# A hub sort on Trainium2: bitonic merges to 32, 64 and 128 in place of odd-even merges with copied ends

**Trace summary.** The page is one execution under the profiler, slowest core; times in us unless marked ns, Lnnn a source line. Parts: engine busy times, 40 slices in busy tenths (PEclk is TensorE's granted clock), DMA queues, the critical chain, the costliest instruction groups (busy, mean ns, idle before and its releaser), DMA issues. The chain is left out here.

```text
span 1404.5 us, 32415 instructions
## 1 busy us (share of the span) xinstructions
PE 1206.0 (86%) x12833; PEld 879.5 (63%) x12833; DVE 1138.2 (81%) x2092; ACT 935.9 (67%) x1691; POOL 735.5 (52%) x988
## 2 busy tenths in 40 slices
PE   5979998999999889899988989899989997877441
PEld 4757776777676676667666767667666574554320
DVE  3441589987999789998889889989999889979950
ACT  1787778885878677777758668676778578524210
POOL 0563354443578546786276555874366554605025
PEclk9988999999999999999999999999999998888655
DMA  4455443644164533445334434426244321411000
GB/s 141 130 164 183 151 146 117 220 134 150 60 189 129 163 114 120 130 135 145 107 109 143 147 97 142 133 87 219 64 158 139 110 79 46 138 51 41 2 8 15
DMA packets 119032, 167.08 MB, mean 119 GB/s; under 512 B 58816, under 2 KB 59472, under 8 KB 118864
## 3 DMA queue, kind: packets, MB, share of 16 engines
q1 hardware_dynamic: 103168, 117.72, 28.6%
q0 software_dynamic: 14336, 46.42, 8.7%
q10 hardware_dynamic: 1360, 0.74, 0.2%
HBM read 114.25 MB, written 50.59 MB: 117 GB/s over the span
## 5 line engine op out<-in xcount | busy, mean ns | idle before, releaser
L535 PE MATMUL psL<-H0A,AT 128*128 128x65 f32 x2048 | 259.5, 285 | 14.2 <-issue 6.4
L535 PEld LDWEIGHTS psL<-H0A,AT 128*128 128x128 f32 x2048 | 250.3, 201 | 25.2 <-issue 21.4
L1471 POOL DMA_INDIRECT rows<-VR,IDX x128 | 166.6, 1302 | 85.6 <-ACT JUNK L851 43.9
L1241 DVE TENSOR_TENSOR HUB<-HUB 128x1472 f32<-128x1472 f32 (+6 forms) x224 | 186.3, 832 | 21.9 <-ACT HUB L953 18.4
L1242 DVE TENSOR_TENSOR HUB<-HUB 128x1472 f32<-128x1472 f32 (+6 forms) x224 | 186.6, 833 | 0.0
L546 PE MATMUL psT<-UM,NEIT 128*128 128x512 f16 (+3 forms) x1024 | 162.5, 305 | 24.6 <-ACT VR L819 13.0
L638 PE MATMUL psG<-OHB,HL 128*64 128x384 f16 (+5 forms) x2048 | 173.7, 321 | 11.2 <-DVE OHB L1176 6.4
L845 ACT ACTIVATE VR<-psT 128x512 f16<-128x512 f32 x256 | 147.7, 597 | 42.5 <-PE psT L574 32.4
L1512 POOL DMA_INDIRECT out<-FR x128 | 152.7, 1193 | 37.4 <-issue 37.0
L629 PE MATMUL psG<-OHB,HL 128*64 128x256 f16 (+1 forms) x2560 | 155.9, 281 | 7.3 <-DVE OHB L1161 6.7
L629 PEld LDWEIGHTS psG<-OHB,HL 128*64 128x64 f16 x2560 | 137.1, 117 | 21.5 <-DVE OHB L1161 9.6
(11 more groups left out here) (134 smaller groups left out, 2260.6 us busy)
## 6 DMA issues: line engine op xcount, KB each, us to landing
AT<-in_adjt SPq DMA_DIRECT2D x128, 512.0 KB, 4.9
RR<-rows SPq DMA_DIRECT2D x128, 288.0 KB, 3.0
FR<-rows SPq DMA_DIRECT2D x16, 272.0 KB, 5.2
X<-in_x SPq DMA_DIRECT2D x16, 256.0 KB, 3.7
h<-VR SPq DMA_DIRECT2D x16, 256.0 KB
rows<-VR,IDX POOLq DMA_INDIRECT x128, 4.2
out<-FR POOLq DMA_INDIRECT x128
CH<-in_ch ACTq DMA_DIRECT2D x1, 192.0 KB, 4.6
```

What stands on the lines that cost most here:

```text
L535: m = e.matmul(ps["L"][:, 65 * t:65 * t + 65], AT[:, n % RING, kk, t * P:t * P + P], H0A[:, T * b + 2 * kp + kk, :], start=(kp == kk == t ...
L1241: e.tensor_tensor(b0, a0, a1, ALU.max)
L1471: e.indirect_dma_start(row_d[:, :], bass.IndirectOffsetOnAxis(ap=IDX[:, gb % 2, t:t + 1], axis=0), VR[:, t, :].bitcast(I32), None).then_in ...
```

**Timings so far.**

| what | value |
|---|---|
| median of 3 runs | 1405.33 us (1402.8 to 1409.74) |
| the profiled execution, its own time | 1406.31 us |
| span in its trace | 1404.5 us |
| TensorE matmuls busy | 1206.0 us (86%) |
| VectorE busy | 1138.2 us (81%) |
| ScalarE busy | 935.9 us (67%) |
| GpSimd busy | 735.5 us (52%) |

**Computes.**

```python
h = jnp.maximum(_layernorm(x, axis=-1), 0.0)
x = x + _L0_gnn_ref(h, adj)              # weighted mean over neighbours
h = jnp.maximum(_layernorm(x, axis=-1), 0.0)
x = x + _L1_gnn_ref(h, adj, nodemask, W1, b1, W2, b2)
# in _L1_gnn_ref:
rem = neigh & (sk > 1) & (rank % sk == sk - 1) & mask[:, :, None]
rem = rem | jnp.swapaxes(rem, 1, 2)
nd = jnp.where(rem, 0.0, adj_) > 0
vals = jnp.where(nd[..., None], x[:, None, :, :], jnp.inf)
s = jnp.sort(vals, axis=2)
nv = nd.sum(2)
for tau, w in zip((0.25, 0.5, 0.75), (0.25, 0.5, 0.25)):
    pos = tau * jnp.maximum(nv - 1, 0)
    # v_lo, v_hi: s at floor(pos) and ceil(pos); frac: what pos has after the point
    agg = agg + w * (v_lo + frac * (v_hi - v_lo))
h = jax.nn.relu((x + agg) @ W1 + b1)
y = h @ W2 + b2                          # times the mask
```

**Change tried.** From size 32 on, the first stage of a merge reads the second run backwards (`prev[:, ::-1, ...]`), and the stages after it compare all pairs at distance k in blocks of 2k, with nothing left over. `MOVED` and `moved` count and copy only for the stages of size 16. All of `ORDER` is another list, of the same letters. Nothing else is changed.

```diff
 ORDER = (
-    "XnnnUUUMAAWAUMMAMRDDUUUAMDDDUDDDMDAAAMWDDDTDDDDMDDUUABRMUTUAABBBBWMMBBBNgrrUrrrrrrNMNsscsskcsUAsUsss"
+    "XnUUnnMMAUUAAWAMMURDMDDUAAUDDDDDUAADMWTDUDDDDDDDDMMUTBRUABBBBBBBrrrrrNrrrMMMNNUAAAssssssgckccMUssUsU"
...
+def halved(x, k):
+
+    v = x.rearrange("q (b h k) n -> q b h (k n)", h=2, k=k)
+    return v[:, :, 0, :], v[:, :, 1, :]
+
+
+def copies(size, p, k):
+    return size == 16 and k != p
...
-        MOVED = [sum(1 for _, p, k in HUB_STAGES[:i + 1] if k != p) for i in range(len(HUB_STAGES))]
+        MOVED = [sum(copies(*stage) for stage in HUB_STAGES[:i + 1]) for i in range(len(HUB_STAGES))]
...
                 size, p, k = HUB_STAGES[i]
-                if k == p:
+                if not copies(size, p, k):
                     return
...
                 src, dst = buffers(i)
-                b0, b1, _ = stage_views(dst, p, k)
                 if size > 16 and k == p:
                     prev, lanes, half = {32: (L16[0], 0, 44), 64: (L32[0], 0, 10), 128: (L64[1], 0, 2)}[size]
                     b0, b1 = dst[:, 0:p, :], dst[:, p:2 * p, :]
-                    a0, a1 = prev[:, :, half:2 * half], prev[:, :, 0:half]
+                    a0, a1 = prev[:, :, half:2 * half], prev[:, ::-1, 0:half]
+                elif size > 16:
+                    (a0, a1), (b0, b1) = halved(src, k), halved(dst, k)
                 else:
-                    a0, a1, _ = stage_views(src, p, k)
+                    (a0, a1, _), (b0, b1, _) = stage_views(src, p, k), stage_views(dst, p, k)
                 e.tensor_tensor(b0, a0, a1, ALU.max)
                 e.tensor_tensor(b1, a0, a1, ALU.min).then_inc(v_bat, 1)
```

More of the change, by code:

```diff
@@ new lines @@
+    "cASSSSssAWcSRMssscssccAhUDMMSSDDDSDMAWlRDDDDDDXDNDDNNDDDDTnUnnUUAAATghMBBMMBBBBBBUMrrrrrrrrsscksssWs"
+    "ccssUsAcUUssLsslccSSSSSsRAAcsscMDUMSSSDDUAALMDMDWRDDDDDDDDFNFFUDDDDDLLNFFFUMLLMFFFAAdWTTMdAmBBBBmBBB"
+    "LBLdrNdUUFffFFUhrgLLemmMrrrrrrAAAUkssssssssdmeddmccelsscsmdccmdssdFmmddetSSSSSeDRVVsDDMssKKKKKKDcUcc"
+    "vDMMAADKKDDDvmFFmUKKSSWUDDDSTDMeBBBLdAAdLUmRmBDDDDXNDddmTmerroWrrNddeFFFLLmmBBddBBrrrrgFmQFFmNessssn"
+    "ssQnAkessnsQsscccMMsLcQLUtQsscsddQsccQmmUAtQtQcFFdFASSSSSSSSmMdMUtLetGDLDmDDDRMtDDFFUddFQQtmmAtDDLLt"
@@ new lines @@
+    "tUAhFAeFlFMMLLMeFFFUTQUUJJWRDDDDJJDDBDNddDMDTAAtBBBLLJMAmrmdFdQQmFQdegQMBrFrmBBBQQtrrdUUrGrmmresssss"
+    "tetdLLUsdNNkcmcmssaMdAssQccssscSSSSmtRdtttFFFMtAsUWUsshcAdccmeQQtttttMMttttQQAAMlSfQSSSWQDDDLLDUUeRQ"
+    "QmQfDQdQmNQddDDDDDNDQQDDQQXQQFQFFmDLTEDDDDAEEmeeVVUNAndnEEEdBLnmmBTvMddMWBBBBBrrtmUmrKrBvgrrrrddEEEG"
+    "ekKsGKoUKmFKFFmsssLLeeddctssccMMSSESAAKQssssssssssccUccmKKEKKUamSSAcFRFFMUQtSQAtMDQQSSADLtDDDtMDDDDA"
+    "MWQQeLddtTUDDDDFFmFmDDDDDQUQLLRtdTAtBdmMgmAMtUQQBBBhUUtBBBBrrerrrMrlrrWkFeMFFLLssNssssFFFQAtJJsAtQsQ"
@@ new lines @@
+    "sssssNJLLUUssJJOOddQNtQcAmAmsceccccddccSmSSmSFSAFFQQdRdmmtQttMUMMDtDeSDttSSdDtdthteQQtDtAMWttRtltmDf"
+    "fDDDmNDDddQmXDDQNdDmQNQeeDDDTQQnDLLQBBUUUdmQnTmQBQrrddBrrVVFBBBBQnFFmmLLrQgQFMMQrrrddQAAQQssssvsskEK"
+    "eKeFFccMKmsmEddsssssKccEsLLAUKKmmdeSUUWSdvSKsAMSmFFFmAARtUddDDDDDcSALLseMMKKKoettcEcUEEsAcmSmSSttWDF"
+    "FMtEEEGGMEtdEDURFdLLDQUDDDDDQeQtDDDmDDmFFFAAQQTdtMUTMBBBBdLLQQBBBBMUQQUFFFLLWtQQAmmrrAQFFFUAerrrreMr"
+    "rhOgsssssssstlddssNccJJJmJmJONddkQQaNsmmccLLQQddeemmtcessQQdAdsssSSSSSDDDDUhcccQRDFFFMtttttUmtAttAMM"
@@ new lines @@
+    "dSSSDDDQQDmWTmDDDDtttttttMttlQQedQDDDUUmRdQBQdDDBQQBLLmTemBBXBffBQBrrddQrNVVgrFQmrrFFQQdQrrNmQLLssss"
+    "KQQsFKQNssssssFFEenEEdUnAmLLkemcsnvcddAceMKMmmUAvddccUtAMEEEFFFSWmGSSKmSMKKdKdeeDDRDDDsstscscUULAALc"
+    "MKMtFFFmAStUmMGdSASSWotdEEEDDDeDmmKKtETUQDDDDLLEUdFFFtdBBMmmLLQQARBhDDDDDtQtQFFFQQATBUtBBeABBMMerLLQ"
+    "QFFFMlgrrrrQtrrrJJJUAMOQksssssssQsULLUUNdmdOQmQJJWccNsstsssddccmmNstfSSSSsseFQQFFddDmRmttDDQQtDDMccD"
+    "AeALLDDMMtccAtQtedtttmfDtttdmetQQtSttdUMQAQQmhdQFFFSSSQLLTQQWRdmQDlDDDXQadQeQDDDUNBQDQQmDBFQQFFQmENd"
@@ new lines @@
+    "EEdmmeKBBTBVBBBgVEEErerLdLdmNnrrrmrrrvKkvnKEEssUsssUssssEEssseKnsosMMddsKKKAAAKKKQcWUccEUmmdcMMcccmt"
+    "QdQsdmeeFFFUAASdSmSSSLLmDDRtDDDAtcUMDDDQDtFFUFdMSSSmdeAAWUQTtdDDDDmMtdBBMtLBLRFrFFmmQQLLhDDDtDDQeQlU"
+    "teFFFUMBMQQTrNLLFFFrGJJAAAMULLJBBNUQBddUBmtmddGMgFQFrFrOOQrJmJmrrAUNtkeetssssssssQQcctdtssssscsQQcWd"
+    "tmmStSSSRacestdsDtdDDtAAMctcmcmhddffMMtUAtmAMtSSSSeWdtlRDDDDDmtQtNtQQttXDQdDDQUUQDDNLLQQNmAQQemQnDDD"
+    "QTQDDddQnVVFQQFFAnmTvBBQUBBQQQdEmeeMMMdgvmAmrrrrBBKBEEUKddLLkBrrrrFFEEKEFmmosssssstsssddKeKKKLLKKcMK"
@@ new lines @@
+    "FFFmmcceessddtASSScmSdtUURULLsEEssEcQcWmcssAtEEMeQQcmAAQQtUFSMFFQQSSSdtMAtdmtLLDDDDDMFFFdLtRLtmmDDDU"
+    "DFFFQQhWeMtLLelTDDDDFFFUtJQDQUDDGDDtLLJMBBAAMBTBFFFUUNBBBBQddJmLLmtJJdQQQQNdgmmArrrerrrrrMsAssssssss"
+    "sstdtQQtUNUmOOtdtmtcdttdttkhGtAtassesssmmtQcetdtcceQQccmcSSSSSWQQdQFQARmeMQQDddUcDFFSSQQAmmLLDKQKKDS"
+    "DAQlDDDQQddWDDDDDDDDDKQQmTfKKQDFFFKQMMMKQKTBBBmBRfEBBeeVVBEEddrrmmeNddLLrmvrBmvNddEEEFFFmKrrrrmgtdee"
+    "dGsLssssssstNctktmmdoLetdsssstEEEctSFFFEmEtcSsssmcQsQQdtQcQccdtcQQmtmSSSSSSQeQLLheFFFLLtFFFQQGttJtJt"
@@ L63 @@
+    "JJtQtJLLtQFFFQtlLLQQdtdtmdFmFFtdmmtQQeeLLtdOtdtmmQtdtdOeQQQmmdQQamdQfQmeedQfQKQQVVdmQFFFQQdQKQvQvmmK"
+    "oQQLLdEmeeFEEQdKdFFmmKKKGddtGeLLmmEEEddmmKKeeddEEtEtmmKtFFFQQtQtdLLtdtmmQQQettFFFQtQdteQtdQOmmtQteQQ"
+    "tJJtJtJJtQQttQtttQtQtttQQtQQaQQQQQEEQQQQQQQQQQEOEEEEEEEEEEOO"
 )
```

**Outcome.** Change in run time: +1.1%.

The changed kernel takes 1422.24 us (median of 10 runs, 1415.13 to 1426.92) beside 1405.05 us for the kernel before (median of 10, 1400.35 to 1412.36). The ratio is 1.0112, with a 95% interval of 1.0088 to 1.0137: it is slower by 1.1%, some 16 us. The profiled execution took 1422.65 us, its span is 1420.8 us.

The account below looks back on a forecast made before the run. No single engine was taken to bound the long middle. VectorE's net 8 us more (18 added, 10 regained) counted as 4, against 12 off TensorE's idle time: about 8 us less, 1397 us, between 1381 and 1417.

Parts of the forecast that it names:

- what the left-out copies give back: Long middle: dropping 120 of 168 end copies from ScalarE takes 12 us off TensorE's idle time and regains 10 on VectorE.
- VectorE's wait for the copies: VectorE waited 18.4 us for ScalarE's end copies; 10 us of this was put down as gained.
- whatever one engine waits for, the others soon wait for too: Premise for the long middle: TensorE, VectorE and ScalarE are coupled, busy 961.58, 955.76 and 767.53 of 1050 us.
- The work added to VectorE: Later merge stages compare 1,096 more pairs per group, twice: 2.2 us a group, 17.9 us of VectorE for the kernel.
- The backward read: Reading one run backwards in a merge was expected to cost nothing more.
- the 2.2 us that a group pays: Larger comparisons in the last group's merge, where VectorE has almost no idle time: 2.2 us, whole in the time.
- What of it reaches the time: VectorE's net 8 us more: slack of 94 us in the middle takes up about half, leaving 4 us in the time.
- The new list: The new order of all work: could shift the time by several us either way.
- The other side that I named: VectorE the true limit, its 18 us nearly whole, some 5 us of waits back: about 1418 us; slower by over 0.5%: 0.27.

**Why the prediction was wrong.**

I forecast 1397 us, a gain, and the kernel takes 1422.24 us beside 1405.05, a loss; that is 25 us more than forecast and above the range, which ended at 1417.

**The step that failed: what the left-out copies give back.** I read ScalarE's 71.2 us of idle time ahead of the copies as time taken from TensorE, put 12 us on it, and counted 10 us of VectorE's wait for the copies as regained, about half of which would show: some 17 us in the time. With the 120 copies left out and all else as before, so that the merges are not finished, the kernel took 1409.5 us beside 1406.56 (ratio 1.0022, 0.9994 to 1.0050): nothing came back. Most of the waits were really gone (ScalarE's fell from 71.2 to 19.9 us), but they were not what the other engines waited for. ScalarE waited instead for TensorE, at its next evictions from PSUM (five kinds of them rose from 168.8 to 230.4 us), and TensorE's idle time moved by 2 us in the middle and by 0.1 us over the whole span (198.5 and 198.4). So it was wrong that whatever one engine waits for, the others soon wait for too. The hint stood in the profile before, where TensorE's longest waits for the two engines (us in total, times, longest) were

```profile
PE psM L684 <- DVE W L1217: 32.5, 14, 6.9
...
PE psT L546 <- ACT VR L819: 13.0, 13, 3.3
```

that is, 32.5 us for the slots that VectorE weights, and 13.0 for the evictions of ScalarE's that I had counted on. VectorE's wait for the copies fell from 18.4 to 5.2 us, more than the 10 that I had counted, and yet its idle time as a whole stayed at 266 to 269 us. The Trainium skill, page "Perfetto Trace Analysis", section "Optimization Strategies", says that when the matmul engine idles for others, those engines are to be optimized that block the critical path. This case agrees: ScalarE was freed of 30 us of work and of 51 us of waiting for VectorE, and TensorE's idle time and the time of the kernel stayed.

**The work added to VectorE was sized well.** I forecast 17.9 us more from 1.02 ns for an element. With the comparisons alone enlarged VectorE was busy 19.9 us longer under the list of before (1157.8 against 1137.9) and 18.7 us under the changed one (1145.5 against 1126.8). The Trainium skill, page "VectorE: DVE Perf Modes", section "The TRN2 errata — SBUF-src ops pay a fixed extra latency per instruction", puts the addition of two float32 tensors of N elements at (N+151)/0.96 ns. Carried over to max and min, an estimate, that is 0.89 us for 704 elements and 0.52 for 352, and the traces agree with 0.88 and 0.52. The backward read costs nothing, as forecast: 704 elements take 0.88 us in the stage that reads backwards and in the one that does not. I also expected the 2.2 us that a group pays to show whole in the last group's merge; it grew by 1.5 us under the list of before and by 2.1 under the changed one.

**What of it reaches the time** I put at about half, 9 of 18 us, before anything regained. Measured were about 4.5 us under the list of before and 6.2 under the changed one, a quarter to a third, each give or take some 5 us. So half lies towards the upper end of what was measured.

**The new list** I set at zero, give or take several us. It costs about 6.5 us with the old comparisons and no copies, and 8.2 with the changed sort, each give or take some 5 us. It makes TensorE wait about 26 us more in three places, of which 7 to 11 us remain as idle time in the middle, and it puts more work into the last group's merge, which took 6.2 and 6.8 us longer with it. Which of its moves does that is open; no list in between was tried.

**The other side that I named** was 1418 us: VectorE as the true limit, its 18 us counted nearly whole, and some 5 us of waits regained. The number came near, but by accident: VectorE's work cost 4.5 to 6.2 us, no waits came back as time, and the list, which that account left out, cost at least as much.

So the main cause of the slower kernel is that a part which gives nothing in time (+0.2%, within its uncertainty of none, for leaving out the copies) was bought with two that cost: larger comparisons (+0.3 to 0.4%) and a list of work (+0.5 to 0.6%) that leaves TensorE idle longer. Taken in the order copies, comparisons, list, the steps are 0.0022, 0.0032 and 0.0058; they add up to the measured 0.0112, as such steps must. The split holds for this order of the parts: with the list changed first, and all copies still made, the kernel took 1480.34 us, and leaving out the copies then gave 67 us back.

**What to carry to other kernels.**

Idle time of an engine in front of one instruction is worth something only if an engine with little idle time of its own waits behind it; look first at what the busiest engines wait for, and ask where the freed engine will wait next. Where a static list orders the work of all engines, a change of the work and a change of the list are two changes: time them apart, for the same 120 copies cost nothing under one list and 67 us under another. And work added to an engine that is some 90% busy in a stretch need not show in full: here a quarter to a third of it did, within an uncertainty as large as that.

**What the runs showed of the hardware.**

The same instructions took VectorE less time in sum under the changed list: 1126.8 us busy beside 1137.9 under the list of before, with the old comparisons and no copies, and 1145.5 beside 1157.8 with the changed sort. Of the operations of the hub stages, with the old comparisons and no copies, the max went from 188.4 to 182.5 us, and the min stayed (185.7 and 185.4). Each figure is from one execution; what the difference comes from was not tried.
